# Query and tail stages of a perceiver layer: squares split in two, transposes and waits moved

**Profile.** The page is one execution under the profiler, slowest core; times in us unless marked ns, Lnnn a source line. Parts: engine busy times, 40 slices in busy tenths (PEclk is TensorE's granted clock), DMA queues, the critical chain, the costliest instruction groups (busy, mean ns, idle before and its releaser), DMA issues. The chain is left out here.

```text
span 1478.0 us, 31543 instructions
## 1 busy us (share of the span) xinstructions
PE 1386.3 (94%) x5980; PEld 936.6 (63%) x5980; DVE 1259.4 (85%) x5006; ACT 1202.5 (81%) x4843; POOL 982.6 (66%) x1505
## 2 busy tenths in 40 slices
PE   5997999999999999999999999999999999966886
PEld 4664666666666666666666666666666666854554
DVE  6776888998989898889989898998998998756985
ACT  5886889898898989898988988898989887535763
POOL 4000788888989898889889898988888885010000
PEclk9998999999999999999999999999999999986998
DMA  4000000000000000000000000000000001000000
GB/s 143 38 1 1 1 2 24 4 21 16 10 23 1 24 1 23 2 23 2 23 13 13 23 1 25 1 23 2 23 1 27 22 30 64 1 1 1 8 7 16
DMA packets 9849, 25.30 MB, mean 17 GB/s; under 512 B 736, under 2 KB 6016, under 8 KB 9520
## 3 DMA queue, kind: packets, MB, share of 16 engines
q1 hardware_dynamic: 9648, 23.49, 4.4%
HBM read 22.44 MB, written 1.05 MB: 16 GB/s over the span
## 5 line engine op out<-in xcount | busy, mean ns | idle before, releaser
L1014 ACT ACTIVATE c_unused<-c_prod 124x128 f32<-124x128 f32 x1664 | 493.1, 298 | 83.6 <-DVE c_prod L1238 77.5
L1554 POOL TENSOR_TENSOR c_acc<-c_acc,c_prob 123x1024 f32<-123x1024 f32 (+1 forms) x192 | 461.9, 2406 | 23.9 <-ACT c_prob L1021 23.2
L1249 DVE CUSTOM_DVE_ANT_0 c_multiplied<-psK,c_c 124x128 f32<-124x128 f32 x1664 | 381.5, 285 | 57.0 <-PE psK L809 57.0
L808 PE MATMUL psK<-wkh,c_cTh 128*124 128x512 f32 x832 | 413.5, 497 | 10.9 <-DVE c_cTl L1277 9.2
L828 PE MATMUL psO<-c_prob,raw 123*128 123x512 f32 (+1 forms) x832 | 392.1, 594 | 0.0
L1238 DVE TENSOR_TENSOR c_prod<-psK,c_c 124x512 f32<-124x512 f32 x416 | 286.0, 688 | 53.4 <-PE psK L809 40.1
L809 PE MATMUL psK<-wkl,c_cTh 128*124 128x512 f32 x832 | 329.6, 396 | 0.0
L1014 ACT ACTIVATION_READ_ACCUMULATOR c_unused<-c_prod 124x1 f32 x1664 | 311.3, 187 | 0.0
L1260 DVE TENSOR_TENSOR c_prob<-psS,c_ss 124x512 f32<-124x512 f32 x416 | 265.7, 680 | 0.5 <-POOL c_ss L1537 0.5
L1021 ACT ACTIVATE c_prob<-c_prob,shift 124x1024 f32<-124x1024 f32 x208 | 236.6, 1137 | 0.4 <-DVE c_prob L1260 0.4
L808 PEld LDWEIGHTS psK<-wkh,c_cTh 128*124 128x124 f32 x832 | 154.2, 185 | 114.7 <-DVE c_ss L1249 47.5
(11 more groups left out here) (314 smaller groups left out, 2165.2 us busy)
## 6 DMA issues: line engine op xcount, KB each, us to landing
raw<-in_ctx SPq DMA_DIRECT2D x16, 799.5 KB
raw<-in_L_xattn_Wq SPq DMA_DIRECT2D x3, 512.0 KB, 9.5
xs<-in_x SPq DMA_DIRECT2D x1, 1024.0 KB, 5.8
big<-in_L_xattn_Wk SPq DMA_DIRECT2D x1, 1024.0 KB, 8.7
c_prod<-in_L_xattn_Wo SPq DMA_DIRECT2D x1, 1024.0 KB, 5.3
out<-s_y SPq DMA_DIRECT2D x8, 128.0 KB, 1.7
big<-in_L_ffn_W_qkv SPq DMA_DIRECT2D x1, 768.0 KB, 12.5
raw<-in_L_xattn_Wv SPq DMA_DIRECT2D x1, 768.0 KB, 4.1
```

Source lines behind the costliest of these rows:

```text
L808: nc.tensor.matmul(psK[0:ROWS, c % 2, :], cTh[:, slot, :], T.wkh[:, cols], start=True, stop=False)
L1014: last = nc.scalar.activation(unused[:, j, :], prod[:, k % 2, c // 2, j * CD:(j + 1) * CD], ACT.Copy, accum_out=ss[:, k % 2, 0, h:h + 1])
L1249: last = nc.vector.tensor_tensor_reduce(multiplied[:, j, :], psK[0:ROWS, 1, cols], c2[:, k % NT, :], 1.0, 0.0, ALU.mult, ALU.add, ss[:, k ...
L1554: nc.gpsimd.tensor_tensor(acc[0:rows, batch % 2, :], acc[0:rows, batch % 2, :], prob[0:rows, probs(s), :], ALU.add).then_inc(S.acc, 1)
```

**Old kernel.**

| what | value |
|---|---|
| time, median of 3 runs | 1481.54 us (1479.16 to 1481.94) |
| the profiled execution | 1480.01 us, its span 1478.0 us |
| busy over the span | PE 1386.3 us (94%), DVE 1259.4 (85%), ACT 1202.5 (81%), POOL 982.6 (66%) |
| granted TensorE clock, mean | 0.974 of full |
| query stage, busy between 37 and 74 us | PE 36.53 us, DVE 29.01, ACT 30.29, POOL 0.00 |
| granted clock from 20 to 37 us, and from 37 to 74 us | 0.80, and 1.00 |

**Task.**

```python
def _L0_xattn_ref(hidden_states, encoder_hidden_states, Wq, Wk, Wv, Wo, gq, gk):
    q = (hidden_states @ Wq).reshape(B, Sq, H, D)          # B 16, Sq 64, H 16, D 128, 256 columns in
    k = (encoder_hidden_states @ Wk).reshape(B, Skv, H, D) # Skv 1601, 128 columns in
    v = (encoder_hidden_states @ Wv).reshape(B, Skv, H, D)
    q = rmsnorm(q, gq)
    k = rmsnorm(k, gk)
    scores = jnp.einsum('bqhd,bkhd->bhqk', q, k) * scale
    attn = jax.nn.softmax(scores, axis=-1)
    out = jnp.einsum('bhqk,bkhd->bqhd', attn, v)
    return out.reshape(B, Sq, H * D) @ Wo

x = x + _L0_xattn_ref(_layernorm(x), ctx_1024, ...)   # the query stage and the main loop
x = x + _L0_attn_ref(_layernorm(x), ...)              # quantised self-attention
x = x + _L0_ffn_ref(_layernorm(x), ...)               # gated attention
```

**Change tried.** In the query stage the product of the squares with ones, in full float32, is replaced by two products in the reduced-precision form; GpSimd makes the high part of the squares (it adds a zero) and the low part (it subtracts), and these products move one step later in the pipeline. x is loaded in four pieces, and statistics and normalization go by halves of it. The first item waits for its half of the rows alone, the four blocks of Wk are turned behind the products of the first two items, and the low parts of the second to fourth quarters of Wq are made in twelve pieces behind the squares of the first twelve items. The clearing of `raw` is cut in four pieces at items 20 to 23. The Newton step writes back to the PSUM bank of the sums. In the tail the denominators move behind the first segment of products, on all engines.

```diff
...
         gain_row, gain_all = psM[0:1, 0:P], psM[:, P:P + 1]
-        GAIN_AT, GAIN_ALL_AT = 28, 30
+        GAIN_AT, GAIN_ALL_AT = 25, 28
+
+        WK_AT, WQ_AT = ((0, 1), (2, 3)), (0, 1, 3)
+        wk_banks = (psO[:, 0, :], psO[:, 1, :], psT[:, :], psM[:, :])
+        FIRST = (NPAIR // 2) // PW
+
+        def low_part(m):
+
+            q, k, part = 1 + m // 4, m // 2 % WC, m % 2
+            return (q, k, part) if q < KC else None
+
+        ZERO_AT = (20, 21, 22, 23)
+        ZERO = [slice(2 * NT * CD * n // 4, 2 * NT * CD * (n + 1) // 4) for n in range(4)]
 
...
         @block.sync
         def _(sp):
-            sp.dma_start(T.xs[:, :, :], dram["x"].rearrange("b q c -> (b q) c").rearrange("(n p) c -> p n c", p=P)).then_inc(S.x, 16)
+            x = dram["x"].rearrange("b q c -> (b q) c").rearrange("(n p) c -> p n c", p=P)
+            for j, sem in enumerate(x_there):
+                sp.dma_start(T.xs[:, PW * j:PW * (j + 1), :], x[:, PW * j:PW * (j + 1), :]).then_inc(sem, 16)
             for q, sem in enumerate(wq_there):
-                sp.dma_start(wq(q), dram["L0_xattn_Wq"].rearrange("(k p) n -> p k n", p=P)[:, :, quad(q)]).then_inc(sem, 16)
+                for k in range(WC):
+                    sp.dma_start(wq(q)[:, k, :, :], halved(dram["L0_xattn_Wq"].rearrange("(k p) n -> p k n", p=P)[:, :, quad(q)])[:, k, :, :]).then_inc(sem, 16)
                 if q == 0:
-                    sp.dma_start(g2[:, 0:1], dram["L0_xattn_gq"].rearrange("(p a) -> p a", a=1)).then_inc(S.gains, 16)
-                    sp.dma_start(g2[:, 1:2], dram["L0_xattn_gk"].rearrange("(p a) -> p a", a=1)).then_inc(S.gains, 16)
                     sp.dma_start(wk, dram["L0_xattn_Wk"]).then_inc(S.wk, 16)
             sp.dma_start(wqkv, dram["L0_ffn_W_qkv"].rearrange("(k p) n -> p k n", p=P)).then_inc(S.wqkv, 16)
             sp.dma_start(wgate, dram["L0_ffn_W_gate"]).then_inc(S.wgate, 16)
-            sp.wait_ge(S.zeroed, 1)
+            sp.wait_ge(S.zeroed, len(ZERO))
             for b in range(2):
                 load_context(nc, sp, T, dram, 0, b, (S.context, S.context))
...
-            for q in range(KC):
-                pool.wait_ge(S.wqh, q + 1)
-                nc.gpsimd.tensor_tensor(wql[:, :, quad(q)], wq(q), wqh[:, :, quad(q)].bitcast(F32), ALU.subtract).then_inc(S.wql, 1)
-
-            pool.wait_ge(S.wql, KC)
-            nc.gpsimd.memset(T.raw[:, :], 0.0).then_inc(S.zeroed, 1)
+            nc.gpsimd.memset(blank[:, :], 0.0).then_inc(S.blank, 1)
+            for k in range(WC):
+                pool.wait_ge(S.wqh, k + 1)
+                nc.gpsimd.tensor_tensor(halved(wql[:, :, quad(0)])[:, k, :, :], wq(0)[:, k, :, :], halved(wqh[:, :, quad(0)])[:, k, :, :].bitcast(F32),
+                                        ALU.subtract).then_inc(S.wql0, 1)
+            pool.wait_ge(S.blank, 1)
+
+            def step(n, m, o):
+                if m is None:
+                    return
+                pool.wait_ge(S.square, m + 1)
+                if m >= 2:
+                    pool.wait_ge(S.total, m - 1)
+                nc.gpsimd.tensor_tensor(squareh[:, m % 2, :], square[:, m % 2, :], blank[:, :].broadcast_to([P, BANK]), ALU.add).then_inc(S.squareh, 1)
+                pool.wait_ge(S.squareh, m + 1)
+                nc.gpsimd.tensor_tensor(squarel[:, m % 2, :], square[:, m % 2, :], squareh[:, m % 2, :].bitcast(F32), ALU.subtract).then_inc(S.squarel, 1)
+                if low_part(m) is not None:
+                    q, k, part = low_part(m)
+                    pool.wait_ge(S.wqh, WC + q)
+                    nc.gpsimd.tensor_tensor(halved(wql[:, :, quad(q)])[:, k, part, :], wq(q)[:, k, part, :],
+                                            halved(wqh[:, :, quad(q)])[:, k, part, :].bitcast(F32), ALU.subtract).then_inc(S.wql, 1)
+                if m in ZERO_AT:
+                    if m == ZERO_AT[0]:
+                        pool.wait_ge(S.wql, 2 * WC * (KC - 1))
+                        pool.wait_ge(S.wql0, WC)
+                    nc.gpsimd.memset(T.raw[:, ZERO[ZERO_AT.index(m)]], 0.0).then_inc(S.zeroed, 1)
+
+            steps(step)
 
...
-            for q in range(2, KC):
-                transpose_wk(q)
-            pe.wait_ge(S.lnTl, NPAIR // PW)
-            pe.wait_ge(S.wkTl, KC)
...
+                pe.wait_ge(S.wkTl, KC)
...
                 if n is not None:
                     h, g = items[n]
-                    if h % HB == 0 and g == 0:
-                        pe.wait_ge(S.wql, h // HB + 1)
+                    if n < GROUPS:
+                        pe.wait_ge(S.lnTl, FIRST * (n + 1))
+                    if h and h % HB == 0 and g == 0:
+                        pe.wait_ge(S.wql, 2 * WC * (h // HB))
                     if n >= 2:
                         pe.wait_ge(S.qgl, n - 1)
                     i = 0
                     for k in range(WC):
+                        if n == 0:
+                            pe.wait_ge(S.wql0, k + 1)
                         for w, x in ((wqh, xTh), (wql, xTh), (wqh, xTl)):
                             last = nc.tensor.matmul(psK[:, n % 2, :], w[:, k, h * P:(h + 1) * P], x[:, k, g * BANK:(g + 1) * BANK],
                                                     start=(i == 0), stop=(i == 3 * WC - 1))
                             i += 1
                     last.then_inc(S.q, 1)
-                if m is not None:
-                    pe.wait_ge(S.square, m + 1)
-                    if m >= 2:
-                        pe.wait_ge(S.newton, m - 1)
-                    nc.tensor.matmul(psS[:, m % 2, :], T.ones[:, :], square[:, m % 2, :], start=True, stop=True).then_inc(S.total, 1)
+                    if n < len(WK_AT):
+                        for q in WK_AT[n]:
+                            transpose_wk(q)
                 if o is not None:
+                    if o == 0:
+                        pe.wait_ge(S.onesr, 1)
+                    if o < GROUPS:
+                        pe.wait_ge(S.wkTl, o + 1)
+                    pe.wait_ge(S.squarel, o + 1)
+                    if o >= 2:
+                        pe.wait_ge(S.root, o - 1)
+                    nc.tensor.matmul(psS[:, o % 2, :], onesr[:, :], squareh[:, o % 2, :], start=True, stop=False)
+                    nc.tensor.matmul(psS[:, o % 2, :], onesr[:, :], squarel[:, o % 2, :], start=False, stop=True).then_inc(S.total, 1)
...
-            inverse_root_guess(nc, act, L, 0, lx[:, 1, :], lx[:, 2, :], lx[:, 0, :])
+                act.wait_ge(wq_there[q], 16 * WC)
+                nc.scalar.activation(halved(wqh[:, :, quad(q)]), wq(q), ACT.Copy).then_inc(S.wqh, 1)
+
             def wk_high(q):
                 act.wait_ge(S.wkT, q + 1)
-                nc.scalar.activation(wkTh[:, HB * q:HB * (q + 1), :], psO[:, q % 2, :].rearrange("p (h c) -> p h c", c=CD),
-                                     ACT.Copy).then_inc(S.wkTh, 1)
-
-            wq_high(0)
-            for q in range(2):
-                wk_high(q)
+                nc.scalar.activation(wkTh[:, HB * q:HB * (q + 1), :], wk_banks[q].rearrange("p (h c) -> p h c", c=CD), ACT.Copy).then_inc(S.wkTh, 1)
+
+            def first_pairs(i):
+
+                return slice(i * NPAIR // 2, (i + 1) * NPAIR // 2)
+
+            for i in range(2):
+                pairs = first_pairs(i)
+                inverse_root_guess(nc, act, L, i, lx[:, 1, pairs], lx[:, 2, pairs], lx[:, 0, pairs])
+            for k in range(WC):
+                act.wait_ge(wq_there[0], 16 * WC)
+                nc.scalar.activation(halved(wqh[:, :, quad(0)])[:, k, :, :], wq(0)[:, k, :, :], ACT.Copy).then_inc(S.wqh, 1)
             for j in range(NPAIR // PW):
                 bank, slot = turned[j]
                 act.wait_ge(S.lnT, PW * (j + 1))
                 nc.scalar.activation(xTh[:, :, j * PW * P:(j + 1) * PW * P], bank[:, slot, :].rearrange("p (k n) -> p k n", k=WC), ACT.Copy).then_inc(S.lnTh, 1)
-            for q in range(2, KC):
-                wk_high(q)
-            for q in range(1, KC):
-                wq_high(q)
 
             def weights_turned(j):
                 k, bank = j // 2, turn_bank(j)
@@ -449,13 +501,17 @@
                 nc.scalar.activation(T.wkh[:, quad(q)], gram_bank(q), ACT.Copy).then_inc(S.gramh, 1)
 
             act.wait_ge(S.consts, 5)
-            act.wait_ge(S.made, 1)
+            act.wait_ge(S.made, 2)
+            nc.scalar.activation(onesr[:, :], T.ones[:, :], ACT.Copy).then_inc(S.onesr, 1)
 
             def step(n, m, o):
+                if o is not None:
+                    act.wait_ge(S.total, o + 1)
+                    nc.scalar.activation(log[:, :], psS[:, o % 2, :], ACT.Ln, scale=1.0 / D, bias=T.eps[:, :]).then_inc(S.log, 1)
                 if n is not None:
                     act.wait_ge(S.q, n + 1)
                     if n >= 2:
-                        act.wait_ge(S.total, n - 1)
+                        act.wait_ge(S.squarel, n - 1)
```

(185 more changed lines are left out.)

**After the run.** The edit cost 2.6% of the run time.

The changed kernel takes 1520.96 us against 1481.74 us: a ratio of 1.0265, 95% interval 1.0247 to 1.0283. It is slower by 39 us. One run of the changed kernel took 6240.21 us and is left out of the ratio; its other four took 1519.49 to 1521.86 us.

What follows compares the result with a forecast made beforehand. In the query stage TensorE was taken as the bound before, GpSimd in the first twelve items after. The sum was 1481.5 - 8 (query stage) - 2 (tail) = 1471.5 us; predicted 1472 us, range 1465 to 1479.

Steps and rivals of the forecast that it cites:

- the main loop at no change: Main loop: the prediction has no term for it; its sum takes only 8 and 2 us off 1481.5 us.
- products start near 19 us: Start of the query stage: with x in pieces and two of four blocks enough, first product near 19 us instead of 22.7.
- the stage end at 131: End of the query stage: 19 + 112 = 131 us, 8 us earlier than before.
- TensorE's sum of squares falls to two cheap products: Query stage: two products of about 410 ns replace two 622 ns records, saving 0.42 us per item, 13.6 us over 32.
- the last twenty items: Query stage, items after the first twelve: 2.9 us each, 58 us for the twenty.
- The mis-sized term: Query stage, first twelve items: 3.8 us each, 46 us, with GpSimd needing 3.6 us plus hand-offs per item.
- GpSimd the bound there: Query stage, first twelve items: splitting squares and making a weight piece takes GpSimd 3.6 us plus hand-offs, so it sets the pace.
- The 2.6 us per item that the forecast gave ScalarE: Query stage: ScalarE's five passes and VectorE's four need about 2.6 us per item, so items fall only to about 2.9.
- filling TensorE's waits: Tail: putting products into TensorE's waits of 2.50 and 0.59 us at the denominators is worth about 2 us.
- The forecast's way to a slower kernel: Query stage, first items: GpSimd takes 4.3 us, TensorE's gaps drop its clock, stage ends 3 us later, near 1484; slower 0.06.

**Why the prediction was wrong.**

The cause of the 39 us is in the main loop, in a part of the change that the prediction did not count. VectorE's Newton step on the softmax denominators was made in place in the PSUM bank of their sums (PSUM is the memory that matmuls write to), and TensorE's sum of the batch's second half, which goes into the same bank, now waits for the end of that step on the first half instead of its start. The start of the step stands one loop step ahead of that product, its end in the same loop step behind other VectorE work. So in 15 of the 16 batches TensorE stands still for up to 2.4 us, 35.4 us together, and the matmuls behind each stop run at a lower clock. With this part alone undone, the changed kernel takes 1467.02 us against 1482.06 us of before, so the rest of the change is worth 15 us where the forecast had 10. With this part alone put into the kernel before, that takes 1536.69 us. With the end of the first half's step moved one loop step earlier and all else kept, the changed kernel takes 1470.42 us.

The Trainium skill, on the page "PSUM — Partial Sum Buffer", section "PSUM bank collisions raise a hardware error", asks for a semaphore between any two engines' accesses to one bank and quadrant (32 of its 128 partitions). By that rule the later wait is not optional once the step reads the bank to its end; no run here shows an access without it.

- **What the forecast left out.** It added up the query stage and the tail and set the main loop at no change. The step that failed is that the changed lines of the main loop were not costed at all: the exchange of one semaphore for a later one stood at nothing, and no reason was given. The rows for it were in the profile before (L839 is the sum, L1439 the end of the step):

```profile
248.69 0.40 PE L839 MATMUL psM<-c_sum_high,c_unit 124*128 124x512 f32 x1
...
250.39 0.69 DVE L1439 SCALAR_TENSOR_TENSOR c_den<-c_den 128x512 f32<-128x512 f32 x1
```

  The sum of the second half started at 248.69 us (its weights were loaded from 248.46 us on), and VectorE's end of the Newton step on the first half ran until 251.08 us. So 2.4 us of wait was to be read, once for nearly each batch. In the query stage the change makes the same exchange, its Newton step in place in PSUM and TensorE waiting for the end of it, for products that now come one step later; there the wait did not grow: TensorE waits 2.1 us for `q_root` in all, where it waited 2.6 us for `q_scaled` before. What costs is where the end of the step stands, and not the exchange by itself.

- **The clock behind the stops.** The stops themselves are 35.4 us, the loop is 57 us longer. The rest is TensorE at a lower clock. At the stop that ended at 237.5 us, the stretches with the wait, right behind it and after that are (length, busy of PE, PEld, DVE, ACT, POOL, granted clock, DMA):

```profile
235.00:237.50 2.50, 0.16 (x1) 0.00 (x1) 2.38 (x11) 1.43 (x10) 1.91 (x6) 0.94 0.00 0
237.50:241.40 3.90, 3.87 (x9) 2.40 (x10) 0.88 (x2) 1.58 (x5) 0.40 (x2) 0.60 0.00 0
241.40:244.00 2.60, 2.60 (x12) 1.93 (x11) 1.30 (x9) 1.40 (x9) 2.40 (x2) 1.00 0.00 0
```

  Nine matmul records that take 2.4 us with the step's separate buffer put back take 3.9 us here, most of them at 1.2 GHz instead of 2.4. In the four microseconds behind each of the 15 stops the mean granted clock is between 0.57 and 0.64. Over the loop TensorE's busy time for the same 4032 records rises by 23.3 us and its idle time by 33.7 us, which makes the 57. The Trainium skill's page "TensorE: Matmul & The Clock Gate", section "HAM oscillation", describes a kernel whose clock fell at a wait in every tile and counts the loss as half of the time spent at the low level. The trace agrees: at a mean clock of about 0.59, four fifths of the four microseconds are at the low level, half of that is 1.6 us, and 15 of them are 25 us, against the 23.3 us by which the busy time rose.

- **The query stage was right in direction and short in size, and the bound was another.** The forecast had its products start near 19 us and the stage end at 131, 8 us earlier; they started at 18.46 us and the stage ended at 124.71, 14.6 us earlier. That TensorE's sum of squares falls to two cheap products held: 400 and 396 ns a record against the two of 622 ns. For the last twenty items 2.9 us each held too (ScalarE's squares of items 13 and 32 start at 59.79 and 115.70 us, 2.94 us apart on average). The mis-sized term is the first twelve items, set at 3.8 us each and measured at 3.2 (squares at 21.42 and 59.79 us). GpSimd's groups of the stage (xcount | busy, mean ns | idle before):

```profile
L346 POOL TENSOR_TENSOR q_squarel<-q_square,q_squareh 128x512 fp32r<-128x512 f32 x32 | 41.4, 1294 | 2.5
L344 POOL TENSOR_TENSOR q_squareh<-q_square,q_blank 128x512 fp32r<-128x512 f32 x32 | 33.3, 1041 | 14.5 <-ACT q_square L515 14.3
...
L350 POOL TENSOR_TENSOR q_wql<-raw,q_wqh 128x256 fp32r<-128x256 f32 x8 | 5.9, 738 | 0.0
```

  The forecast made GpSimd the bound there. But the pieces of Wq's low part are 256 columns of 738 ns and not 512 columns of 1.19 us, so an item needs 3.07 us of GpSimd and not 3.6. It comes close, busy 20.07 of the 21 us from 37 to 58 us, and yet it does not set the pace. The stretches of items 9 to 12, with the pieces, and of items 13 to 16, behind them (length, busy of PE, PEld, DVE, ACT, POOL, granted clock, DMA), take the same time:

```profile
47.04:59.79 12.75, 12.49 (x58) 9.17 (x57) 11.27 (x18) 11.40 (x23) 12.04 (x13) 1.00 0.00 0
59.79:72.53 12.74, 12.49 (x58) 9.12 (x57) 11.27 (x18) 11.38 (x22) 9.66 (x9) 1.00 0.00 1
```

  GpSimd's work falls by 2.4 us and nothing gets faster; TensorE, with 58 records and 12.49 us in both, is the bound. The 2.6 us per item that the forecast gave ScalarE was small as well: from 74 to 111 us, at 2.9 us an item, ScalarE is busy 36.55 of 37 us, other work included, and TensorE 36.96.

- **The tail was right in size, in part by luck.** It was to gain 2 us by filling TensorE's waits, and gained 1.8: from the main loop's last weighing matmul to the first transpose of the self-attention stage it took 84.5 us before (1236.6 to 1321.1) and 82.7 after (1279.7 to 1362.4). The waits of 2.50 and 0.59 us ahead of the denominators are gone, but waits on `c_turned_low` and `c_split`, 2.0, 1.3 and 0.7 us, stand at the products that took their place, and TensorE's time without work in the tail grew from 9.4 to 10.3 us. Its busy time fell from 75.1 to 72.5 us: the granted clock is 1.00 in the tail's first 10 us (1279.7 to 1290 us), where it was 0.69 in its first 11 us before (1236.6 to 1247.6 us).

In the two profiled executions the sum is -14.6 us for the query stage, +57.7 for the main loop to its last weighing matmul, -1.8 for the tail and +2.4 for the rest of the program, together +43.7, which is the difference of the spans, 1521.7 less 1478.0. The code of the rest is untouched; over the profiles of the five kernels it took between 156.9 and 161.0 us.

The forecast's way to a slower kernel, gaps of TensorE in the first items that let its clock fall, did not happen: the granted clock is 1.00 from 20 to 111 us, where it was 0.80 from 20 to 37 us before. What it named, a gap that lowers the clock, happened in the main loop.

**What to carry to other kernels.**

When a buffer is saved by working in place, ask who writes the old place next, and set the time of that write in the profile against the time of the new last read; a semaphore that is exchanged for a later one is a term of the sum like any instruction. A stop of TensorE costs its length and then the matmuls behind it at the lower clock, here 2.4 us and some 1.6 us more. Where the place has to be shared, move the last read ahead: with the end of the step one loop step earlier the changed kernel took 1470.42 us instead of 1520.96.

**What the runs showed of the hardware.**

Stops of up to 2.4 us were enough to take TensorE's clock down behind every one of the 15, in a loop where it is otherwise granted in full. From 150 to 1220 us of the kernel before the longest single wait of TensorE is 1.2 us, and the granted clock is 0.99 or 1.00 in each of six stretches of 120 to 190 us there. Between the two lengths it went either way in the changed kernel: behind a stop of 1.97 us that ended at 143.76 us, early in the loop, matmuls lasted 0.63 us from 145.03 us until about 148 us, and behind one of 1.97 us that ended at 1282.21 us the granted clock stayed at 1.00 until 1290 us. What decides between these was not tested. GpSimd's pass that adds a zero column to 512 columns takes 1041 ns and its subtraction of two tiles of 512 columns 1294 ns, though both write the same form.
